# Output stores of the last phase: issued by ScalarE, four groups behind its high parts, instead of by SyncE

**Profiler page.** How to read it: one execution, slowest core, us unless ns; L and a number is a source line. 1 busy time by engine, 2 the same in 40 slices (tenths; PEclk the granted TensorE clock), 3 DMA queues, 4 the chain that set the end, 5 groups by cost and what they waited for, 6 DMA issues and landing times.

```text
span 743.5 us, 13541 instructions; the slowest of 8 cores (739.2 to 743.5 us)
## 1 busy us (share of the span) xinstructions
PE 627.3 (84%) x4744; PEld 599.4 (81%) x4744; DVE 476.4 (64%) x1010; ACT 438.5 (59%) x972; POOL 430.7 (58%) x484
## 2 busy tenths in 40 slices
PE   1068698999896699999896799999896799799698
PEld 1028598899886699999886799999886799799697
DVE  6992266668763357768773367768773367768766
ACT  2025566678763366678763466678763466368543
POOL 9421289656373279746372379746373389646355
PEclk9999999999998999999998999999998999899889
DMA  8629600100254520000154620000154600000023
GB/s 208 174 44 165 170 1 1 45 1 2 78 150 145 181 75 1 24 23 1 56 159 137 195 82 2 23 23 2 57 160 134 200 2 1 2 1 1 1 88 136
DMA packets 30532, 54.91 MB, mean 74 GB/s; under 512 B 13820, under 2 KB 24726, under 8 KB 29110
## 3 DMA queue, kind: packets, MB, share of 16 engines
q1 hardware_dynamic: 30130, 53.54, 25.1%
q0 software_dynamic: 336, 0.51, 0.4%
HBM read 37.11 MB, written 16.93 MB: 73 GB/s over the span
## 4 chain that ended last, share of the span: by engine, by line
PE 60%; DMA 15%; DVE 12%; POOL 5%; issue 3%; SPq 2%; ACT 2%; DVEq 0%; POOLq 0%
DMA out_dram<-turn 12%; PE ps L919 8%; PE ps L845 6%; PE ps L846 5%; PE ps L847 5%; PE ps L807 4%; PE ps L812 4%; PE ps L808 4%; PE ps L809 4%; PE ps L830 4%; POOL x L518 4%; PE ps L770 3%; DMA x<-in_xt_dram 3%; PE ps L793 3%; PE ps L894 2%
## 5 line engine op out<-in xcount | busy, mean ns | idle before, releaser
L518 POOL TENSOR_TENSOR x<-x,turn 100x322 f32<-100x322 f32 x128 | 159.0, 1264 | 28.7 <-DVE turn L1200 20.2
L498 POOL TENSOR_TENSOR gates<-G,gates 64x256 fp32r<-64x256 f32 x168 | 119.8, 713 | 84.5 <-ACT gates L596 77.7
L544 POOL TENSOR_TENSOR parts<-turn,parts 128x400 fp32r<-128x400 f32 (+1 forms) x84 | 85.9, 1025 | 102.5 <-ACT parts L685 101.7
L1200 DVE TENSOR_TENSOR turn<-ps,turn 100x322 f32<-100x322 f32 x128 | 63.1, 494 | 71.8 <-ACT turn L605 65.9
L919 PE MATMUL ps<-parts,Wself_h 128*128 128x400 f32 x168 | 67.9, 404 | 38.8 <-DVE turn L1298 37.8
L685 ACT ACTIVATE parts<-turn 128x400 fp32r<-128x400 f32 (+1 forms) x84 | 44.1, 525 | 92.8 <-DVE turn L1285 92.4
L845 PE MATMUL ps<-gates,parts 128*100 128x256 f32 x324 | 96.2, 297 | 2.9 <-DVE parts L1218 1.6
L605 ACT ACTIVATE turn<-ps 100x322 f32<-100x322 f32 x128 | 56.2, 440 | 70.9 <-PE ps L812 70.5
L846 PE MATMUL ps<-gates,parts 128*100 128x256 f32 x324 | 91.8, 283 | 0.0
L847 PE MATMUL ps<-gates,parts 128*100 128x256 f32 x324 | 91.6, 283 | 0.0
L807 PE MATMUL ps<-Wh,parts 128*100 128x322 f32 x256 | 85.2, 333 | 1.1 <-DVE turn L1200 0.9
(11 more groups left out here) (144 smaller groups left out, 1616.6 us busy)
## 6 DMA issues: line engine op xcount, KB each, us to landing
out_dram<-turn SPq DMA_DIRECT2D x80, 200.0 KB, 2.4
xring<-in_xc_dram SPq DMA_DIRECT2D x20, 400.0 KB, 3.7
x<-in_xt_dram SPq DMA_DIRECT2D x3, 1800.0 KB
xring<-in_xc_dram SPq DMA_DIRECT2D x7, 600.0 KB, 5.6
x<-in_xt_dram SPq DMA_DIRECT2D x3, 1200.0 KB
x<-in_xt_dram SPq DMA_DIRECT2D x3, 800.0 KB
x<-in_xt_dram SPq DMA_DIRECT2D x1, 2200.0 KB
x<-in_xt_dram SPq DMA_DIRECT2D x1, 1825.0 KB
```

The source lines that it names most:

```text
L498: pool.tensor_tensor(gates[r, GL + at:GL + at + n, r], G[r, GP * g:GP * g + n, :], gates[r, GH + at:GH + at + n, r].bitcast(F32), ALU.subt ...
L518: pool.tensor_tensor(dst, dst, glu[s % 2][0:TK].rearrange("p c f -> p f c"), ALU.add).then_inc(residual_added, 1)
L544: pool.tensor_tensor(vl[:, g % VSLOTS, 0:n, :], vw[:, g % 2, 0:n, :], vh[:, g % VSLOTS, 0:n, :].bitcast(F32), ALU.subtract).then_inc(v_low ...
```

**Starting point.**

| what | value |
|---|---|
| time, median of 3 runs (lowest, highest) | 747.32 us (746.64, 794.23) |
| span of the profiled execution, slowest core (all cores) | 743.5 us (739.2 to 743.5) |
| busy share of the span: PE, DVE, ACT, POOL | 84%, 64%, 59%, 58% |
| chain that ended last: PE, DMA, DVE | 60%, 15%, 12% |
| of it, output stores (`out_dram<-turn`) | 12% |
| last phase of chunk 0, 212 to 230 us: PE busy, DMA share | 9.98 of 18 us, 0.62 |
| 245 to 256 us: PE busy, DMA share | 5.59 of 11 us, 0.56 |
| chunk 1, 383 to 398 us: PE busy; 398 to 408 us: granted clock | 7.70 of 15 us; 0.71 |
| chunk 2, 551 to 565 us: PE busy; 565 to 574 us: granted clock | 7.61 of 14 us; 0.67 |
| chunk 3, 720 to 742 us: PE busy, ACT busy, granted clock | 20.59 and 9.74 of 22 us, 1.00 |

**Task.**

```python
# x: (B=8, C=64, F=161, T=400) float32
u = x.transpose(0, 3, 1, 2).reshape(b * t, c, f)
y = _s4d(u, ...)                 # long convolution over the 64 channels, gelu, Wout, y[:, :H] * sigmoid(y[:, H:])
x = y.reshape(b, t, c, f).transpose(0, 2, 3, 1) + x
g = sigmoid(_conv2d(_layernorm(x, w0, b0), Wg, bg, 0))
x = _conv2d(x, Wi, bi, 0)
y = _conv2d(_layernorm(x * g, w1, b1), Wc, bc, 1)     # three taps over the frequencies
return y
```

**Change tried.** The function `store` moves from SyncE's program into ScalarE's. SyncE issued the store of group g - 3 at the end of step g, after the loads of that step, and waited there for its evacuation. ScalarE issues the store of group g - 4 (STORE_LAG) at the end of its iteration g, after the high part of group g, and the last four behind the loop. Buffers, sizes, semaphores and all that is computed stay as they were.

```diff
+STORE_LAG = 4
@@ SyncE
-            def store(j, g):
-                n = pairs_of(g)
-                sp.wait_ge(out_evacuated, NG * j + g + 1 + PRESET)
-                sp.dma_start(out[j, :, GP * g:GP * g + n, :], oring[:, g % OSLOTS, 0:n, :])\
-                  .then_inc(out_stored[g % OSLOTS], 16)
...
-                for step in range(NG + 3):
+                for step in range(NG):
...
-                    if step >= 3:
-                        store(j, step - 3)
@@ ScalarE, last_phase(j)
+                def store(g):
+                    n = pairs_of(g)
+                    act.wait_ge(out_evacuated, NG * j + g + 1 + PRESET)
+                    act.dma_start(out[j, :, GP * g:GP * g + n, :], oring[:, g % OSLOTS, 0:n, :])\
+                       .then_inc(out_stored[g % OSLOTS], 16)
...
+                    if g >= STORE_LAG:
+                        store(g - STORE_LAG)
                     if early and g + LEAD - 1 == NG - 1:
                         act.activation(table_load[:, :], half[:, :], ACT.Sigmoid)
+                for g in range(NG - STORE_LAG, NG):
+                    store(g)
```

**After the run.** The edit cost 4.4% of the run time.

The changed kernel takes 780.95 us (median of 4 runs, 778.11 to 782.11) against 748.07 us: 1.0437 times as long, 95% interval 1.0414 to 1.0461. It is slower by 33 us, where 717 us was forecast. The 748.07 us is the median of 4 runs, of which a slow one, 794.23 us, is left out of the ratio. The profiled span grew from 743.5 to 779.2 us, on core 2 in both cases.

What follows compares the result with a forecast made beforehand. The prediction took TensorE to bound the last phase except where the three-slot output ring stops it. From 747.3 us it took 28 of idle time and 4 of clock, added 2 for chunk 3: 717 us, between 705 and 734.

Steps and rivals of the forecast that it cites:

- What bounds the loop: Last phase: TensorE bounds it except where the three-slot output ring stops it; 37.8 us of its idle time traced to stores.
- need not wait for its end: Stores in their own queue compete with a token load for transfer engines, 0.56 to 0.62 busy, without draining behind it.
- the gain of 28 us: Last phase: what is left to win of TensorE's 37.8 us idle time after keeping a quarter as lost.
- The cost of the lag: Later issue in the last phase: 2 us lost in chunk 3, elsewhere part of the quarter kept as lost.
- the quarter: Share of TensorE's 37.8 us idle time kept as lost, for slower stores beside a running load and their later issue.
- The slack of the ring: Output ring in the last phase: the lag leaves about two iterations instead of three; in chunk 3 each is about 1.7 us.
- The clock: TensorE's granted clock, 0.71 and 0.67 right after two stalls: a steadier TensorE should return some 4 us more.
- The strongest way to the other side: Engines alternate queues row by row, stores stay 10 to 13 us, later issue costs 5 us: 752 us; no separate chance.

**Why the prediction was wrong.**

The main cause of the slowdown of 33 us is where the store now stands in the order of the work, in two places. Some 20 us come from issuing each store one group later, which puts it right behind a long load: held back alike, with everything still issued by SyncE, the kernel took 767.2 us. Some 14 us come from the last four stores of each chunk, which now stand ahead of ScalarE's work on the next chunk: given back to SyncE, they left 766.8 us of 781. The second queue, the reason for hope, gives nothing.

1. *What bounds the loop: right.* The forecast said that the three-slot output ring stops TensorE in the last phase, and that the long stores are those issued just after a token load. The last phase of chunk 3, the only one without such loads, kept its length of 31 us in every kernel, while those of chunks 0 to 2 changed.

2. *That the stores, in a queue of their own, "need not wait for its end", the end of the token load: the step that failed, and with it the gain of 28 us.* It was argued from the transfer engines being only 0.56 to 0.62 busy. With the stores in ScalarE's queue, but no later than before and the last three of a chunk left with SyncE, the kernel took 744.6 us, 0.9976 (0.9951 to 1.0001) times the kernel before, and the store beside the 1.8 MB load still took 13.39 us, against 13.70 us in one queue. From the load's issue to that store's landing it was, in the first chunk, 15.3 to 16.0 us in one queue and in two, held back or not: 16.0 us in the kernel before, 15.3 us in the changed one. The Trainium skill says in "DMA: Bandwidth & Descriptors", section "Issuing engines are not separate DMA queues", that transfers started from several engines run on the same transfer engines and that only the time to issue them is saved. The trace agrees: an issue took 0.33 us on SyncE and 0.34 us on ScalarE, small beside the 13 us. Cutting the load into nine transfers, with rows of 2 KB instead of 18 KB and everything in one queue, shortened the longest store from 13.7 to 8.4 us and the kernel to 736.5 us.

3. *The cost of the lag, put at 2 us in chunk 3 and a part of the quarter (some 10 us) kept back from the gain: it is 20 us, and in chunks 0 to 2.* With the stores left on SyncE in the one queue and only held back as the change does, the kernel took 767.2 us (1.0273, 1.0255 to 1.029). The slack of the ring was counted in iterations against the usual 2.4 us of landing. What the traces show is the moment: four groups behind, the store waits for the scaling of the very group whose transposition lets the token load go, so it follows that load by 0.6 us each time; in the kernel before, the first two stores behind a load followed it by 2.3 and 1.5 us. The first stall ends at 228 to 229 us with and without the lag, but with it TensorE's work is one group less far by then. The last phases of chunks 0 to 2 grew by 5.7, 8.8 and 6.1 us in that run, chunk 3 by 0.2 us.

4. *The end of the chunk: missing from the sum, 14 us.* The last four stores stand in ScalarE's program ahead of the next chunk's first copies and wait for the last evacuations; ScalarE stood idle there for 27.8 us in three times. With those four stores given back to SyncE the kernel took 766.8 us instead of 781. About 7 of the 14 us come from SyncE: with no stores to wait for, it issued the next chunk's first loads ahead of the last stores. With those loads held back, and all stores on ScalarE, the kernel took 774.1 us. The lag and the chunk's end make up the result: 747 + 20 + 14 = 781 us. By the ratios to the kernel before, which came out 1 to 2 us lower beside some of the runs, the chunk's end is 12 us and SyncE's share of it 5.

5. *The clock, 4 us to be returned: it went the other way.* Core 2's mean granted clock fell from 0.956 to 0.930. In the 8 us behind the first chunk's end it was 0.56 in the changed kernel (268 to 276 us, TensorE busy 6.54 of 8 us) and 0.64 before (258 to 266 us, busy 8.00), where 1 is 2.4 GHz and 0.5 the lower level of 1.2 GHz. In the 10 us ahead of that TensorE had been busy 4.20 us in the changed kernel and 6.97 us before. How much of the 33 us is the clock was not measured apart.

6. *The strongest way to the other side* was that a store in its own queue still takes most of the 10 to 13 us, at 752 us. That is what happened to the stores, but it was priced at 5 us lost, as the later issue was thought cheap and the chunk's end was not seen. Whether the engines take turns row by row was not shown: with the cut loads the longest store was 8.0 us in two queues and 8.4 us in one, on the slowest cores.

**What to carry to other kernels.**

Before a store is moved to another issuing engine, ask what it stands behind: here a second queue did not part it from a load under way, and cutting the load into smaller transfers did far more (736.5 against 747 us). A store that lags by a count of groups is tied to events of the loop; look at what else those events release, since a little later can mean behind a load that holds the store for 13 to 15 us. And whatever an in-order engine issues at the end of a stage, with a wait on another engine, stands in front of its own next stage; let an engine that has nothing else to do wait there.

**What the runs showed that was not expected.**

- A load of 1.8 MB in rows of 18 KB kept a store of 0.2 MB for 13.4 to 14.9 us (first chunk, core 2) whichever engine issued the store, while the transfer engines were 0.68 to 0.69 busy in the kernel before and the changed one. With the same bytes as nine transfers with rows of 2 KB the core moved 250 GB/s instead of 187 in that stretch.
- With the cut loads the changed kernel does not lose: 734.0 us (0.9805 to 0.9849 of the kernel before), beside 736.5 us (0.9832 to 0.9896) with all on SyncE, though its lag and its chunk ends (28.3 us of ScalarE's waits) are still there. The lag, 20 us beside the long loads, is thus not a fixed price. Why its many short waits cost TensorE less (16.9 against 30.1 us on the slowest cores, 13.3 against 22.5 us on core 2) was not taken apart.
- With a second queue but no lag the last phases of chunks 0 to 2 were 2.7 us longer in all than before and the stretches between them 5.4 us shorter, on core 2. Why was not looked into; the kernel's time did not move beyond its interval.
